# A graph network kernel: half of the second layer's features as fp16 pairs in fourteen chunks

**Profiler page.** One profiled execution on the slowest core, in us unless ns is written; L12 is line 12 of the kernel. 1 busy time (PEld: TensorE's weight loads), 2 busy tenths in 40 slices (PEclk: granted clock), 3 DMA queues, 4 the chain that ended last, 5 costly groups with the idle time before them and its releaser, 6 DMA issues.

```text
span 764.0 us, 14997 instructions
## 1 busy us (share of the span) xinstructions
PE 731.2 (96%) x5384; PEld 486.7 (64%) x5384; DVE 688.7 (90%) x1752; ACT 659.9 (86%) x1374; POOL 177.5 (23%) x152
## 2 busy tenths in 40 slices
PE   8999999898999999999999999999999998999992
PEld 6665444464786567666865686567656865656782
DVE  5999898888899999999999999999999999788798
ACT  6997998589789788988897889889988998798885
POOL 4553000212101421141123112312230223101122
PEclk9999999999999999999999999999999999999996
DMA  6651000301000020002000200020012001000002
GB/s 190 184 176 43 1 1 0 85 27 50 7 1 1 12 101 2 1 15 98 2 1 15 97 1 2 29 84 1 1 42 70 3 1 43 14 1 1 1 2 110
DMA packets 16921, 28.97 MB, mean 38 GB/s; under 512 B 2384, under 2 KB 3536, under 8 KB 16848
## 3 DMA queue, kind: packets, MB, share of 16 engines
q1 hardware_dynamic: 16848, 28.02, 11.5%
HBM read 19.62 MB, written 8.39 MB: 37 GB/s over the span
## 4 chain that ended last, share of the span: by engine, by line
PE 51%; DVE 23%; ACT 20%; issue 4%; POOL 1%; DVEq 0%; ACTq 0%; POOLq 0%
PE ps L533 49%; ACT gbuf_x L807 5%; ACT gbuf_y L807 5%; DVE z L1042 3%; ACT z L807 3%; DVE lst_y L1013 3%; ACT gbuf_x L820 2%; DVE z L1127 2%; PE ps L685 2%; ACT z L833 1%; DVE cell_x L1067 1%; DVE gbuf_x L1061 1%; DVE gbuf_x L1074 1%; DVE gbuf_x L1056 1%; ACT z L820 1%
## 5 line engine op out<-in xcount | busy, mean ns | idle before, releaser
L533 PE MATMUL ps<-z,W 128*128 128x256 f16 (+2 forms) x1872 | 310.2, 317 | 7.5 <-DVE z L1083 7.4
L533 PEld LDWEIGHTS ps<-z,W 128*128 128x128 f16 x1872 | 178.6, 98 | 111.2 <-DVE z L1083 10.2
L807 ACT ACTIVATE gbuf_x<-ps,gbias 128x512 f32<-128x512 f32 (+2 forms) x194 | 119.2, 668 | 4.3 <-PE ps L533 4.2
L807 ACT ACTIVATE gbuf_y<-ps,gbias 128x256 f32<-128x256 f32 (+1 forms) x252 | 114.2, 501 | 8.4 <-PE ps L533 8.3
L533 PE MATMUL ps<-hst_y,W 128*128 128x256 f16 (+1 forms) x840 | 114.5, 286 | 0.0
L807 ACT ACTIVATE z<-ps,gbias 128x336 f32<-128x336 f32 (+2 forms) x178 | 91.7, 577 | 11.6 <-PE ps L533 11.4
L533 PEld LDWEIGHTS ps<-hst_y,W 128*128 128x128 f16 x840 | 81.7, 98 | 21.1 <-DVE hst_y L1083 0.5
L1164 POOL TENSOR_TENSOR lmv_x<-lmv_x,minus_half 128x8 f32<-128x8 f32 x16 | 29.8, 1863 | 168.7 <-DVE lmv_x L1033 168.7
L533 PE MATMUL ps<-hst_x,W 128*128 128x512 f16 (+2 forms) x312 | 60.8, 343 | 0.3 <-DVE hst_x L1083 0.2
L533 PE MATMUL ps<-z,hst_x 128*128 128x512 f32 x128 | 55.5, 594 | 0.8 <-ACT z L775 0.8
L895 DVE SCALAR_TENSOR_TENSOR z<-ps,z 128x512 f16<-128x512 f32 x64 | 43.1, 684 | 12.5 <-ACT z L850 7.1
(11 more groups left out here) (158 smaller groups left out, 1405.9 us busy)
## 6 DMA issues: line engine op xcount, KB each, us to landing
gbuf_y<-in_xn_dram SPq DMA_DIRECT2D x32, 256.0 KB, 2.9
z<-in_xn_dram SPq DMA_DIRECT2D x32, 256.0 KB, 3.3
out_dram<-z SPq DMA_DIRECT2D x32, 256.0 KB, 2.0
gbuf_x<-in_WihT_dram SPq DMA_DIRECT2D x4, 256.0 KB, 3.2
gbuf_x<-in_WhhT_dram SPq DMA_DIRECT2D x4, 256.0 KB, 3.1
hst_x<-in_W1T_dram SPq DMA_DIRECT2D x1, 128.0 KB, 2.9
hst_x<-in_W2T_dram SPq DMA_DIRECT2D x1, 128.0 KB, 2.7
wg<-in_Wg_dram SPq DMA_DIRECT2D x2, 64.0 KB, 2.4
```

The costliest lines, as they stand in the source:

```text
L533: return pe.matmul(o, w, m, start=start, stop=stop, skip_group_check=True)
L807: a(gate_buf(u, q), gate_bank(g, u, q), ACT.Tanh if q == "g" else ACT.Sigmoid, bias=gbias[:, at:at + 1], scale=scale).then_inc(g_a[t], 1)
```

**Timings so far.**

| | before |
|---|---|
| time, median of 3 runs | 764.5 us |
| profiled execution: its own time / span | 765.77 / 764.0 us |
| busy over the span: PE / DVE / ACT / POOL | 96% / 90% / 86% / 23% |
| second layer, PE: fp32 matmul records `ps<-z,hst_x` 128x512 | 128 (two for each of 64 matmuls), 55.5 us busy |
| second layer, ACT: ReLU `z<-z,bn` 128x512 | 64, 48.1 us busy; one chunk each 1.61 us with its weight slice |
| second layer, POOL | idle; in the first layer a subtraction 128x512 fp32 to fp16 takes 1.158 us |
| granted TensorE clock in the second layer | 1.00 |

**Computes.**

```python
def _L0_gnn_ref(features, A, W1, b1, g1, be1, W2, b2, g2, be2):
    ...                                    # A_hat: normalised adjacency
    agg = jnp.einsum('nm,bmd->bnd', A_hat, features)
    x = agg.reshape(-1, d)
    h = jax.nn.relu(_batchnorm(x @ W1.T + b1, g1, be1))    # 16384 x 256
    out = h @ W2.T + b2                                    # 16384 x 128: the second layer
    out = _batchnorm(out, g2, be2)
    return out.reshape(b, n, -1)

x = _layernorm(x + _L0_gnn_ref(x, adj, ...), axis=-1)
x = _layernorm(x + _L1_gnn_ref(x, adj, ...), axis=-1)      # two graph layers and four LSTMs
```

**Change tried.** In the odd chunks from 5 to 31 half 1 of the features is held as a high fp16 part (cast by VectorE) and a low fp16 part (subtracted by GpSimd) in four slots `rp` over the buffer of the input ring, and TensorE takes three fp16 products in place of one fp32 product. The weights are scaled by 64 (`w2`) and split (`w2h`), so the results are scaled back in the eviction and in the batch moments.

```diff
--- before.py
+++ after.py
...
@@ -52,6 +52,15 @@
 
 WARM_LOAD, WARM_DEGREES, WARM_AHAT, WARM_NORM1, WARM_NORM2 = 6, 6, 3, 22, 15
 LSTM_PIECES = 8
+PAIRED = list(range(5, CHUNKS, 2))
+PAIR_SLOTS = 4
+
+
+def pair_no(k):
+
+    return sum(p <= k for p in PAIRED)
+
+
 BN_STEPS = 6
 FIRST_HALVES = ((0, 0), (1, 0), (0, 1), (1, 1))
 BANK_GATE = "igfo"
...
@@ -298,6 +307,7 @@
         xa = gbuf["y"][:, :, :, :].rearrange("p a q c -> p (a q) c")
         x_ring = xa[:, 0:4, :]
         agg = xa[:, 4:6, :].rearrange("p a c -> p (a c)").bitcast(F16).rearrange("p (a l c) -> p a l c", a=2, l=2)
+        rp = x_ring.rearrange("p a c -> p (a c)").bitcast(F16).rearrange("p (a l c) -> p a l c", a=PAIR_SLOTS, l=2)
         xp = xa[:, 6:8, :].rearrange("p a c -> p (a c)").bitcast(F16).rearrange("p (a l c) -> p a l c", a=2, l=2)
 
         early = cell["x"][:, :, :].rearrange("p a (q c) -> p (a q) c", c=P)
...
@@ -307,6 +317,7 @@
         ahath = early[:, 1, :].bitcast(F16).rearrange("p (l c) -> p l c", l=2)
         early = hst["x"][:, :, :, :].rearrange("p a l c -> p (a l c)").bitcast(F32)
         w1, w2 = early[:, 0:HID], early[:, HID:2 * HID].rearrange("p (h c) -> p h c", h=HALVES)
+        w2h = early[:, 3 * HID:3 * HID + P].bitcast(F16).rearrange("p (l c) -> p l c", l=2)
         w1h = early[:, 2 * HID:3 * HID].bitcast(F16).rearrange("p (l r) -> p l r", l=2)
         v1 = sb("v1", [P, 3, HALVES])
         v2 = sb("v2", [P, 3])
...
@@ -590,8 +602,17 @@
 
             def layer2(k, h, n):
 
+                o = ps[:, k % UNROLL, :]
+                if h == 1 and k in PAIRED:
+                    pe.wait_ge(w2_lo, 1)
+                    pe.wait_ge(rl_p, pair_no(k))
+                    r = rp[:, pair_no(k) % PAIR_SLOTS, :, :]
+                    mm(o, w2h[:, 0, :], r[:, 0, :], False, False)
+                    mm(o, w2h[:, 1, :], r[:, 0, :], False, False)
+                    return mm(o, w2h[:, 0, :], r[:, 1, :], False, True)
+                pe.wait_ge(w2_a, 1)
                 pe.wait_ge(r_act, n)
-                return mm(ps[:, k % UNROLL, :], w2[:, h, :], z[:, h, cols(k)], h == 0, h == HALVES - 1)
+                return mm(o, w2[:, h, :], z[:, h, cols(k)], h == 0, h == HALVES - 1)
 
             for n, (k, h) in enumerate(FIRST_HALVES):
                 last = layer2(k, h, n + 1)
...
@@ -768,6 +789,9 @@
             act.wait_ge(ld_misc, 144)
             a(wgh[:, :, 0, :], wg[:], ACT.Copy, scale=WS).then_inc(pre_a, 1)
             a(idh[:], ident, ACT.Copy, scale=1.0 / HS).then_inc(pre_a, 1)
+            a(w2, w2, ACT.Copy, scale=WS).then_inc(w2_a, 1)
+            act.wait_ge(w2_a, 1)
+            a(w2h[:, 0, :], w2[:, 1, :], ACT.Copy).then_inc(w2_a, 1)
 
 
 
...
@@ -916,13 +940,15 @@
             z_stats(CHUNKS - 2, 0)
             z_stats(CHUNKS - 2, 1)
 
-            def bn_moments(st, st_s, st_no, mv, bn, b, d, before):
+            def bn_moments(st, st_s, st_no, mv, bn, b, d, before, scale=1.0):
+
 
                 dve.wait_ge(st_s, st_no)
                 v.bn_aggr(mv, st).then_inc(d, 1)
                 dve.wait_ge(d, before + 1)
-                v.tensor_scalar(bn[:, 0:1], mv[:, 1:2], EPS, None, ALU.add).then_inc(d, 1)
-                v.tensor_tensor(bn[:, 3:4], mv[:, 0:1], b, ALU.add).then_inc(d, 1)
+                v.tensor_scalar(bn[:, 0:1], mv[:, 1:2], 1.0 / (scale * scale), EPS, ALU.mult, ALU.add).then_inc(d, 1)
+                v.scalar_tensor_tensor(out=bn[:, 3:4], in0=mv[:, 0:1], scalar=1.0 / scale, in1=b, op0=ALU.mult,
+                                       op1=ALU.add).then_inc(d, 1)
                 dve.wait_ge(d, before + 3)
                 v.tensor_tensor(mv[:, 0:1], b, bn[:, 3:4], ALU.subtract).then_inc(d, 1)
 
...
@@ -976,9 +1002,21 @@
                 s = slice(k * WSL, (k + 1) * WSL)
                 low(W[:, :, 1, s], wst[:, :, s], W[:, :, 0, s], WS).then_inc(w_lo, 1)
 
+
+            def pair_high(k):
+                i = pair_no(k)
+                if i > PAIR_SLOTS:
+                    dve.wait_ge(o_mm, PAIRED[i - 1 - PAIR_SLOTS] + 1)
+                dve.wait_ge(r_act, HALVES * (k + 1))
+                v.tensor_copy(rp[:, i % PAIR_SLOTS, 0, :], z[:, 1, cols(k)]).then_inc(rh_d, 1)
+
+            dve.wait_ge(w2_a, 2)
+            low(w2h[:, 1, :], w2[:, 1, :], w2h[:, 0, :], 1.0).then_inc(w2_lo, 1)
             for k in range(CHUNKS - 1):
+                if k + 3 in PAIRED:
+                    pair_high(k + 3)
                 dve.wait_ge(o_mm, k + 1)
-                v.tensor_scalar(z[:, 0, cols(k)], ps[:, k % UNROLL, :], 1.0, None, ALU.mult)
+                v.tensor_scalar(z[:, 0, cols(k)], ps[:, k % UNROLL, :], 1.0 / WS, None, ALU.mult)
                 v.bn_stats(stats2[:, k, :], ps[:, k % UNROLL, :]).then_inc(o_cp, 1)
                 if k:
                     w_low(k - 1)
...
@@ -997,8 +1035,9 @@
             k = CHUNKS - 1
             dve.wait_ge(o_mm, k + 1)
             v.bn_stats(stats2[:, k, :], ps[:, k % UNROLL, :]).then_inc(o_st, 1)
-            bn_moments(stats2[:, :, :].rearrange("p k s -> p (k s)"), o_st, 1, mv2[:, 0, :], bn2[:, :, 0], v2[:, 0:1], bn2_d, 0)
-            v.tensor_scalar(z[:, 0, cols(k)], ps[:, k % UNROLL, :], 1.0, None, ALU.mult).then_inc(o_cp, 1)
+            bn_moments(stats2[:, :, :].rearrange("p k s -> p (k s)"), o_st, 1, mv2[:, 0, :], bn2[:, :, 0], v2[:, 0:1], bn2_d, 0,
+                       scale=WS)
+            v.tensor_scalar(z[:, 0, cols(k)], ps[:, k % UNROLL, :], 1.0 / WS, None, ALU.mult).then_inc(o_cp, 1)
             bn_affine(mv2[:, 0, :], bn2[:, :, 0], v2[:, 1:2], v2[:, 2:3], bn2_d, bn2_p, 1, 0)
             w_low(k - 1)
             w_low(k)
...
@@ -1151,9 +1190,18 @@
                 pool.wait_ge(xh_a, k + 1)
                 gp.tensor_tensor(xp[:, k % 2, 1, :], x_ring[:, k % UNROLL, :], xp[:, k % 2, 0, :],
                                  ALU.subtract).then_inc(xl_p, 1)
-            for bn, h, d, p in ((bn1, 0, bn1_d, bn1_p), (bn1, 1, bn1_d, bn1_p), (bn2, 0, bn2_d, bn2_p)):
+
+            def bn_power(bn, h, d, p):
                 pool.wait_ge(d, h * BN_STEPS + 2)
                 gp.tensor_tensor(bn[:, 1, h:h + 1], bn[:, 0, h:h + 1], minus_half[:, 0:1], ALU.pow).then_inc(p, 1)
+
+            bn_power(bn1, 0, bn1_d, bn1_p)
+            bn_power(bn1, 1, bn1_d, bn1_p)
+            for k in PAIRED:
+                pool.wait_ge(rh_d, pair_no(k))
+                r = rp[:, pair_no(k) % PAIR_SLOTS, :, :]
+                gp.tensor_tensor(r[:, 1, :], z[:, 1, cols(k)], r[:, 0, :], ALU.subtract).then_inc(rl_p, 1)
+            bn_power(bn2, 0, bn2_d, bn2_p)
 
             def turn_c(order, gw, gx, gy):
                 for kind, j, _, g in steps(order, {"w": gw, "x": gx, "y": gy}):
```

More of the change, by code:

```diff
@@ L215 @@
     "lin2": {"a": {0, 1, 2, 3}},
-    "apply1": {"a": {1, 3}},
-    "apply2": {"a": {0, 1}},
+    "apply1": {"a": {1, "1-", 3, "3-"}},
+    "apply2": {"a": {0, "0+", 1, "1+"}},
 }
@@ L356, in gnn_kernel @@
         bn1_d, bn1_p = sem("bn1_d"), sem("bn1_p")
+        rh_d, rl_p, w2_a, w2_lo = sem("rh_d"), sem("rl_p"), sem("w2_a"), sem("w2_lo")
         r_act, o_mm, o_cp, o_st = sem("r_act"), sem("o_mm"), sem("o_cp"), sem("o_st")
```

**Outcome.** The changed kernel takes 769.98 us (median of 8 runs, 767.43 to 771.65 us) against 764.5 us for the kernel before (8 runs, 762.05 to 767.96 us). The profiled execution has a span of 769.3 us, against 764.0 us before.

What follows compares the result with a forecast made beforehand. The prediction took TensorE to bound the second layer before the change and VectorE after it. VectorE's first stall, 47.4 us of work and 4.9 us of casts end 5.9 us later: 764.5 + 5.9 gives 770.4 us, range 767.0 to 773.0 us.

Steps and rivals of the forecast that it cites:

- its sum for the second layer: Second layer: VectorE reaches the last statistics at 87.34 + 47.4 + 4.9 = 139.6 us instead of 133.67 us, 5.9 us later.
- VectorE took the bound over from TensorE: Second layer: VectorE, nearly as full as TensorE, gets 14 casts, 4.9 us, with only 2.2 us of idle to take them.
- The stall at the start of the layer: Ahead of the eviction of chunk 2, the cast for chunk 5 waits for its ReLU: VectorE stalls about 3.5 us.
- The price of a cast: On VectorE a 128x512 cast lasts 0.426 us, counted as 0.35 us each after overlap; 4.9 us for 14.
- TensorE's gain: In 14 chunks, three fp16 products (0.68 us) replace one fp32 half (0.87 us): 2.6 us freed, worth nothing if VectorE bounds.
- GpSimd off the path: Second layer: GpSimd's subtractions, about 1.16 us each, have three chunks of lead and lie off the path.
- VectorE's room: Second layer before the change, 84 to 133.6 us: VectorE idles only 2.2 us, so its work is about 47.4 us.
- The rival that the forecast named: Second layer: TensorE's four PSUM banks of lead swallow the first stall, leaving 2.7 us, 767.2 us; within half a per cent 0.14.

**Why the prediction was right, and where its sum was off.**

The forecast was slower, 770.4 us; measured were 770.0 us. Several of its steps held, but its sum for the second layer was 1.4 us too large, and 0.8 us of the measured span came from a place ahead of that layer, where the forecast had nothing. The two partly cancelled, so that the number came within half a microsecond is luck; that it was slower, and which engine did it, is not.

- **The main cause, as forecast: VectorE took the bound over from TensorE.** In the fourteen chunks it gets one more operation, the cast, and it had too little time to spare. From the first eviction of the second layer to its last statistics (the stretch) the trace shows 56.92 us in place of 52.45 us: 3.4 us of stall and 14 casts of 0.34 us, less the 3.7 us that VectorE had to spare. With the wait for the ReLU taken away this was 53.48 us, with ten of the fourteen casts cut to 8 columns 54.31 us, and with both 50.87 us, less than before the change (to take the wait away, cast and subtraction were given an earlier chunk's data, so those two kernels are for timing only). With both, the kernel took 760.85 us against 762.23 us for the kernel before on the same chip.
- **The stall at the start of the layer: right.** The forecast had VectorE wait about 3.5 us, because the cast for chunk 5 stands ahead of the eviction of chunk 2 and ScalarE had not made chunk 5 yet. The trace has one pause of 3.41 us there. Taking the wait away gave 3.44 us back in the stretch; moving the cast one chunk later left 1.94 us of pause and gave 1.39 us back.
- **The price of a cast: right.** 0.35 us was forecast, and casts are 0.33 to 0.34 us apart from the eviction after them. Ten casts cut to 8 columns gave 2.61 us, 0.26 us each, since the small ones still take 0.08 us. The Trainium skill, VectorE: DVE Perf Modes, section "The perf-mode tier table", says that `tensor_copy` and `tensor_scalar` on fp32 in SBUF can run at double rate, while fp32 with an operand in PSUM cannot; the trace agrees, with 0.34 us for the cast and 0.60 us for an eviction of the same 128x512, start to start.
- **TensorE's gain is worth nothing while VectorE is the bound: right.** The forecast freed 2.6 us on TensorE. The trace shows 3.22 us for two chunks in place of 3.43 us, so about 14 x 0.21 = 2.9 us. With the products put back to fp32, and the casts and subtractions left in place, the stretch was 56.92 us again: the gain had gone into TensorE's waits and its earlier end.
- **GpSimd off the path: right for the time, wrong in the picture.** The forecast had GpSimd's subtractions off the path, with three chunks of lead. That lead does not keep TensorE from waiting: it waited 3.0 us for the subtractions, as VectorE's casts came late. But with ten subtractions cut to 8 columns the stretch was 56.94 us, and with the cast a chunk later those waits were 5.0 us in a faster kernel.
- **The step that failed: VectorE's room, the time that it had to spare.** The sum took VectorE's work from 84 us on as 47.4 us, the time to 133.6 us less 2.2 us of idle, and came to 5.9 us more for the layer; measured were 4.47 us. After the eviction of chunk 2 the changed kernel needs 138.95 - 88.47 = 50.48 us, and without 13 casts of 0.34 us it would be 46.1 us, while the kernel before took 133.67 - 83.89 = 49.78 us. So the room was 3.7 us and not 2.2 us. The reason is in how idle time is read. Neighbouring operations of VectorE overlap by 0.08 us, and this overlap is lost at each wait: a chunk that waited showed 0.23 us of idle but took 1.72 us from start to start, against 1.40 us without a wait, which is 0.32 us of room. Nine evictions after the first and the last statistics waited like this: 3.2 us. Four more evictions (those at 97.62, 104.49, 114.79 and 118.22 us) came 0.04 to 0.22 us later than at the pace of the changed kernel, 0.44 us together, with no wait listed for them. Two of the evictions that waited, in the kernel before:

```profile
119.94 0.69 DVE L981 TENSOR_SCALAR z<-ps 128x512 f32<-128x512 f32 x1 [0.23 <-PE ps L533]
...
121.66 0.69 DVE L981 TENSOR_SCALAR z<-ps 128x512 f32<-128x512 f32 x1 [0.23 <-PE ps L533]
```

- **What the forecast did not have: 0.8 us ahead of the layer.** The forecast had nothing change there, and in the profiled executions the first eviction comes at 82.03 in place of 81.22 us. Of this 0.14 us come from inputs that landed later, and some 0.6 us from one slow operation near 6.3 us (last section). It is not a steady cost of the change: in four of the other kernels with the casts the same eviction comes at 81.20 to 81.58 us. How often it happens in executions that were not profiled is not known. The extra work on the weights (`w2` scaled, `w2h` made) was off the path: from the first aggregation of the moments to the first eviction 6.83 us in place of 6.77 us.

So the layer's 4.5 us and the 0.8 us ahead of it make 5.3 us, the difference of the two spans, where the forecast had 5.9 us from the layer alone. The times alone, with an interval of 3.1 to 6.2 us, could not tell these apart. The rival that the forecast named, the stall swallowed and 767.2 us in the end, did not come: VectorE had become the bound, and taking its stall away gave all of it back, 3.44 us for 3.41 us.

**What to carry to other kernels.**

Before work is moved off the busiest engine, compare each engine's own start-to-start time for one turn: here TensorE had 1.72 us and VectorE 1.40 us per chunk, but VectorE's extra work after some chunks had used up most of the difference and left it 3.7 us over the layer, less than the 4.8 us of the fourteen casts alone. An operation that is placed early in the stream of an engine makes all that stands behind it wait for its input; at the start of a layer, where the producer has just begun, a long lead is a stall, once (3.4 us with a lead of three chunks, 1.9 us with two). Waits of an engine (TensorE's 3.0 us for GpSimd here) and the chain of waits (ScalarE's ReLUs up to 121 us) name candidates, and only a run that removes one of them tells what it costs.

**What was not expected of the hardware.**

Ahead of the layer a small operation of VectorE, the scaling of the adjacency matrix, took 1.22 us in place of 0.29 us. The timelines near 6.2 us, of the kernel before:

```profile
6.15 0.29 DVE L884 TENSOR_SCALAR cell_x<-cell_x,sm 128x128 f32<-128x128 f32 x1 [0.55 <-POOL sm L1149]
6.35 2.27 POOL L1152 TENSOR_TENSOR gbuf_y<-gbuf_y 128x512 f16<-128x512 f32 x2 [0.24 <-ACT gbuf_y L744]
```

and of the changed kernel:

```profile
6.27 1.15 POOL L1191 TENSOR_TENSOR gbuf_y<-gbuf_y 128x512 f16<-128x512 f32 x1
6.29 1.22 DVE L908 TENSOR_SCALAR cell_x<-cell_x,sm 128x128 f32<-128x128 f32 x1 [0.55 <-POOL sm L1188]
```

Where GpSimd's subtraction begins 0.02 us earlier, VectorE's operation on SBUF ends only after it. The same was seen in the kernels with ten small casts (1.17 us) and with ten small subtractions (1.17 us). Where VectorE began first it took 0.28 to 0.29 us: in the kernel before, and in the four others that have the casts too (those without the wait for the ReLU, with and without the small casts, that with fp32 products and that with the cast a chunk later). Which of the two begins first seems to go with when the first inputs land, which differs by some tenths of a microsecond over the traces; no run here forces it either way. The Trainium skill, SBUF — State Buffer, section "Who interferes with whom", says that VectorE in a two-port mode and GpSimd share one pair of SBUF ports, and that the second to begin stands still until the first is done; the trace agrees, with VectorE's end at 7.51 us and GpSimd's at 7.42 us.

The next such place is in every kernel, also in the one before: the low part of the adjacency matrix, 128x128, begins on VectorE at 7.75 to 8.91 us. In the kernel with ten small casts it begins after GpSimd's second subtraction has ended and takes 0.28 us. In the seven others it begins before that and takes 0.33 to 1.17 us (0.93 us in the kernel before), and in each of them it ends 0.14 to 0.15 us after GpSimd.

In the second layer the fourteen subtractions slowed nothing: the evictions, which read PSUM, took 0.682 us on average beside them, against 0.688 us before. The casts never ran beside them, as each subtraction has ended at least 1.4 us before the next cast begins.
